# The second attention and its output projection: order of the sync queue, first row maxima through a partition-first scratch, first loads on ScalarE's queue, outputs split into fp16 and turned by DMA

## The chip, the cores and the metric

One core of one Trainium2 chip runs the whole program. The metric is device time in microseconds (us). The engines are TensorE (PE, with its weight loads PEld), VectorE (DVE), ScalarE (ACT), GpSimd (POOL) and SyncE (SP); SP issues DMAs, and its queue is written SPq in the rows.

## The reference

The input is `x` of 2048 tokens by 256. Six blocks follow one another: a routed low-rank block, a small attention, the routed block again, a mixture of experts, a second attention, and the mixture of experts again. Each takes the layer norm of `x` and adds its result to `x`. The change touches the second attention only:

```
x = x + _L1_attn_ref(_layernorm(x), Wqkv, Wo)     # 16 query heads and 4 key-value heads of 128, T = 2048
xq, xk, xv = split(x @ Wqkv);  xq, xk = rotary(xq), rotary(xk)
scores = einsum('bqhd,bkhd->bhqk', xq, xk) * 128 ** -0.5     # plus the causal mask
probs  = softmax(scores)
out    = einsum('bhqk,bkhd->bqhd', probs, xv).reshape(B, S, 2048) @ Wo
```

## The kernel before

The stages run one after another, each a block of five instruction streams that ends with a barrier. Three concern us: `qkv1` makes queries, keys and values and leaves them in DRAM; `attn1` does the attention of 16 heads; `wo1` multiplies its output by `Wo` and adds it to `x`. Every fp32 matrix product is done with fp16 pieces, a high one and a low one: `PRODUCT` names the three products of pieces that are summed.

**attn1.** Tokens come in 16 tiles of 128, and four tiles are a chunk of 512. Scores are held with keys on partitions and queries in columns. One head has 20 units (`Attn1Plan.units`): unit u is a chunk c of queries against a pair of key tiles, so that chunk c has 2c + 2 units and the last two of them lie on the causal diagonal. For each unit PE makes scores (L1756 to L1758), DVE adds the negated row maximum (L1692 and L1697), ACT takes the exponential twice, once as fp16 and once as fp32 (L1730), POOL subtracts to get the low piece (L1637), and three units later (`LAG`) PE multiplies by the values into the one accumulator `o_ps` (L1777 to L1779). When a chunk is complete, DVE divides by the sum (`put_out`, L1671 and L1675) into `att`, and PE waits for that before it starts the next chunk in `o_ps`.

**Row maxima.** An estimate of the maximum of each query is made one head ahead from the high pieces alone: PE makes 40 products per head with queries on partitions (L1742), DVE reduces them (L1656, L1661, L1666) to `mx`, four columns per chunk. Head 0 has its first 12 made before anything else (`FIRST`), the rest while units 0 to 5 run (`CATCH_UP`). The maxima stand on partitions but are wanted along columns, on all partitions. So `spread_row` writes them to DRAM (L1566: 512 pieces of 4 bytes, the scratch being ordered by token), waits, and reads them back as a broadcast (L1569) into `row`. POOL adds the causal mask of the diagonal tiles (`mask_row`, L1625) at units that `masked_after` lists.

**The order of the DMAs** is that of SP's program, which waits in order: after the first loads (L1578 to L1581) come row 0 of head 0, the values, row 1, the queries of head 1, rows 2 and 3; then for each head the queries two heads on, the rows of the next head, and the stores of `att` (`store`, L1573), which go as fp32 with tokens outermost to `att_scr`. PE asks at the start of head h for the queries of head h + 1 (L1792).

**wo1.** Eight loops, each of two token tiles. A tile of `att_scr` (1 MB) is loaded, PE turns its 16 heads (L1887, fp32), ACT and DVE split each turned group into fp16 pieces (L1852, L1864), PE multiplies (L1896, 48 matmuls a tile), DVE adds to `x` (L1872) and takes the statistics for the next norm. `program` opens the DRAM scratches (L1911 to L1916).

Of the kernel before, what the change touches and what calls it, by code (L numbers as in the profile page):

```python
# [16 lines left out]
F32 = mybir.dt.float32  # L17
F16 = mybir.dt.float16
# [5 lines left out]
P = 128  # L24
# [1426 lines left out]
class Attn1Plan:  # L1451
# [10 lines left out]
    GROUP = H1 // G1  # L1462

# [28 lines left out]
    @classmethod  # L1492
    def masked_after(cls, h, u):

        first = ((0, 1), (2, 2), (6, 3))
        later = ((1, 0, 2), (8, 0, 3), (12, 1, 0), (16, 1, 1))
        early = [(h, c) for v, c in first if h == 0 and v == u]
        return early + [(h + d, c) for v, d, c in later if v == u and 0 < h + d < H1]


def attn1(nc, k, a):
# [4 lines left out]
    with ExitStack() as stack:  # L1506
# [6 lines left out]
        row = m.sb("row", [P, T])  # L1513
        rowm = m.sb("rowm", [P, CHUNKS, CT, P])
# [6 lines left out]
        att = m.sb("att", [P, CHUNKS, CT, D1])  # L1521
# [11 lines left out]
        row_out = m.sem("row_out")  # L1533
# [8 lines left out]
        o_used = m.sem("o_used")  # L1542
        stored = [m.sem(f"stored{c}") for c in range(CHUNKS)]
# [3 lines left out]
        def _(sp):  # L1547
# [34 lines left out]
            spread_row(0, 0)  # L1582
            load_v(0)
            spread_row(0, 1)
            load_q(1)
            for c in range(2, CHUNKS):
                spread_row(0, c)
            for h in range(H1):
                if h + 2 < H1:
                    if h > 0:  # L1590
                        sp.wait_ge(scored, h * PU)
                    load_q(h + 2)
                if h + 1 < H1:
                    spread_row(h + 1, 0)
# [414 lines left out]
```

## Time and profile before

| what | us |
|---|---|
| median of 3 runs (2298.33 to 2299.76) | 2299.29 |
| the profiled execution's own time | 2294.79 |
| its span | 2293.0 |
| PE busy in the span | 2001.3 (87%) |
| DVE, ACT, POOL busy | 1703.0, 1142.3, 913.2 |
| matmuls of wo1 (L1896), 768 of them | 2002.9 to 2118.9 |

Times in rows count from the start of the span. attn1 lies between about 1037 and 1988 us and wo1 between about 1988 and 2120. Busy time of PE is modelled with overlapping matmuls: the mean of one is its latency, and how often one starts is read from the timeline. "Idle before" and what follows the arrow say what ended the wait. PEclk is the granted clock, 1.00 being 2.4 GHz and 0.50 being 1.2 GHz.

### The profile page before, as it was taken

Reading aid. Unit: us, or ns where it says so; the run is one execution under the profiler, and the core shown is the slowest. Engines: PE = TensorE matmul, PEld = TensorE weight load, DVE = VectorE, ACT = ScalarE, POOL = GpSimd, SP = SyncE. Lnnn points to the kernel's source line nnn. Section 1 sums busy time; section 2 is a strip of 40 time slices with the busy share of each in tenths; the row PEclk is TensorE's granted clock in tenths of the full one; section 3 lists DMA queues with packets and bytes.
Section 4 is the critical chain, followed back from the end, with each engine's and each line's share of the span. In section 5 each row is a group of like instructions: output and inputs, shape, how many; then the busy total and the mean of one; then the engine's idle time right before and its main releaser. Section 6 shows DMA issues by size and latency. Waiting matters only on the chain. (4 is left out here: it accounts for less than half of the span.)

```text
span 2293.0 us, 45394 instructions
## 1 busy us (share of the span) xinstructions
PE 2001.3 (87%) x17344; PEld 1240.1 (54%) x17344; DVE 1703.0 (74%) x3584; ACT 1142.3 (50%) x1674; POOL 913.2 (40%) x790
## 2 busy tenths in 40 slices
PE   4669999998469979982899999999999999899898
PEld 3323333334445544440566666666666666688565
DVE  6569989984775668882888888888888887443665
ACT  1315666686325323330466666666666666532332
POOL 0000000000204426661577777777777777500122
PEclk8659999999769989995999999999999999999799
DMA  1240000000220014444323333234222232132000
GB/s 49 49 66 1 2 1 2 1 2 8 69 92 1 1 24 138 138 139 103 74 66 66 56 84 66 57 57 93 57 57 57 57 61 47 64 135 110 1 19 19
DMA packets 164988, 125.45 MB, mean 55 GB/s; under 512 B 61612, under 2 KB 147004, under 8 KB 159936
## 3 DMA queue, kind: packets, MB, share of 16 engines
q1 hardware_dynamic: 164800, 122.89, 21.8%
q8 instruction: 124, 2.03, 0.5%
q14 instruction: 64, 0.52, 0.2%
HBM read 76.06 MB, written 46.53 MB: 53 GB/s over the span
## 5 line engine op out<-in xcount | busy, mean ns | idle before, releaser
L1637 POOL TENSOR_TENSOR attn_low<-attn_prob,attn_high 128x1024 f16<-128x1024 f32 (+2 forms) x448 | 604.3, 1368 | 231.9 <-ACT attn_prob L1730 230.8
L1730 ACT ACTIVATE attn_high<-attn_shift 128x1024 f16<-128x1024 f32 (+2 forms) x448 | 320.8, 716 | 364.4 <-DVE attn_shift L1697 329.7
L1777 PE MATMUL attn_o_ps<-attn_v,attn_high 128*128 128x129 f16 x2176 | 388.6, 219 | 33.3 <-DVE attn_att L1675 25.5
L816 DVE TENSOR_REDUCE attn_part<-attn_ring_ps 128x1 f32<-128x512 f32 (+3 forms) x640 | 348.7, 602 | 65.0 <-PE attn_ring_ps L891 53.2
L1778 PE MATMUL attn_o_ps<-attn_v,attn_high 128*128 128x128 f16 x2176 | 388.7, 221 | 0.0
L1779 PE MATMUL attn_o_ps<-attn_v,attn_low 128*128 128x129 f16 x2176 | 387.8, 218 | 0.0
L1661 DVE TENSOR_REDUCE attn_part<-attn_max_ps 128x1 f32<-128x512 f32 x384 | 262.3, 685 | 115.7 <-PE attn_max_ps L1742 115.7
L878 ACT ACTIVATE attn_prob<-attn_score_ps 128x1024 f32<-128x1024 f32 (+3 forms) x320 | 269.5, 897 | 122.8 <-PE attn_score_ps L936 67.3
L1697 DVE TENSOR_TENSOR attn_shift<-attn_score_ps,attn_row 128x1024 f32<-128x1024 f32 (+3 forms) x384 | 308.5, 817 | 21.0 <-PE attn_score_ps L1758 19.8
L1730 ACT ACTIVATE attn_prob<-attn_shift 128x1024 f32<-128x1024 f32 (+2 forms) x448 | 315.9, 705 | 0.0
L1777 PEld LDWEIGHTS attn_o_ps<-attn_v,attn_high 128*128 128x128 f16 x2176 | 209.7, 96 | 77.7 <-issue 47.3
L1742 PE MATMUL attn_max_ps<-attn_kk,attn_q 128*128 128x512 f16 (+3 forms) x640 | 225.6, 354 | 29.0 <-DMA attn_kk<-qk_scr 12.4
L1756 PE MATMUL attn_score_ps<-attn_q,attn_kk 128*128 128x512 f16 (+3 forms) x640 | 223.5, 349 | 27.1 <-DMA attn_q<-qk_scr 27.1
L905 PE MATMUL attn_ring_ps<-a_ks,a_qs 48*128 48x512 f16 (+3 forms) x640 | 206.5, 370 | 34.7 <-POOL attn_mx L784 22.9
L1131 POOL TENSOR_TENSOR f_hid_pieces<-f_hid,f_hid_pieces 128x512 f16<-128x512 f32 x72 | 83.1, 1157 | 383.9 <-ACT f_hid_pieces L1212 383.3
L1757 PE MATMUL attn_score_ps<-attn_q,attn_kk 128*128 128x512 f16 (+3 forms) x640 | 223.5, 349 | 0.0
L1758 PE MATMUL attn_score_ps<-attn_q,attn_kk 128*128 128x512 f16 (+3 forms) x640 | 223.4, 349 | 0.0
L1778 PEld LDWEIGHTS attn_o_ps<-attn_v,attn_high 128*128 128x128 f16 x2176 | 210.7, 97 | 22.9 <-issue 0.5
L1779 PEld LDWEIGHTS attn_o_ps<-attn_v,attn_low 128*128 128x128 f16 x2176 | 214.4, 99 | 0.0
L1241 PE MATMUL f_h_ps<-f_xT,w 128*128 128x512 f16 x864 | 202.2, 385 | 0.0
L298 POOL TENSOR_TENSOR gw<-f_gw_raw,gw 128x16 f16<-128x16 f32 x1 | 0.2, 218 | 466.9 <-ACT f_gw_raw L293 466.9
L905 PEld LDWEIGHTS attn_ring_ps<-a_ks,a_qs 48*128 48x128 f16 x640 | 56.0, 95 | 180.2 <-DVE attn_part L816 146.7
(214 smaller groups left out, 3310.2 us busy)
## 6 DMA issues: line engine op xcount, KB each, us to landing
qk_scr<-qkv_qk SPq DMA_DIRECT2D x80, 256.0 KB, 2.8
attn_row<-row_scr SPq DMA_DIRECT2D x64, 256.0 KB, 4.3
att_scr<-attn_att SPq DMA_DIRECT2D x64, 256.0 KB, 4.9
wo_att<-att_scr SPq DMA_DIRECT2D x16, 1024.0 KB, 4.8
attn_q<-qk_scr SPq DMA_DIRECT2D x15, 1024.0 KB, 9.3
v_scr<-qkv_v SPq DMA_DIRECT2D x16, 256.0 KB, 3.2
attn_v<-v_scr SPq DMA_DIRECT2D x8, 512.0 KB, 11.3
a_qs<-q_scr SPq DMA_DIRECT2D x12, 256.0 KB, 9.2
```

What stands on the lines that cost most here:

```text
L816: dve.tensor_reduce(part[:, qt, h, kc:kc + 1], ring_ps[:, i % BANKS, 0:w], AX.X, ALU.max) \
L878: act.activation(prob[:, u % plan.RING, 2 * pair:2 * pair + 2, off:CHUNK], score_ps[:, pair, :, off:CHUNK], ACT.Exp, scale=SCALE).then_inc ...
L905: ins = pe.matmul(out[:, 0:w], qs[rows, 2 * g + h // 2, qt * P:(qt + 1) * P], ks[rows, g // 2, kc * CHUNK:kc * CHUNK + w], start=True, sto ...
L1637: ins = pool.tensor_tensor(low[:, u % plan.RING, s, off:CHUNK], prob[:, u % 2, s, off:CHUNK], high[:, u % plan.RING, s, off:CHUNK], ALU.su ...
L1661: dve.tensor_reduce(part[:, qt, kc:kc + 1], max_ps[:, n % 2, 0:w], AX.X, ALU.max) \
L1697: ins = dve.tensor_tensor(shift[:, u % 2, s, off:CHUNK], score_ps[:, u % 2, s, off:CHUNK], bcast(row[:, c * CHUNK + off:(c + 1) * CHUNK].r ...
L1730: ins = act.activation(out, shift[:, u % 2, s, off:CHUNK], ACT.Exp, scale=SCALE)
L1742: pe.matmul(max_ps[:, n % 2, 0:w], q[:, h % plan.QUERIES, 0, qt * P:(qt + 1) * P], kk[:, h // plan.GROUP % 2, 0, kc * CHUNK:kc * CHUNK + w ...
L1756: pe.matmul(out, keys[:, 0, :], queries[:, 0, :], start=True, stop=False)
L1777: pe.matmul(o_ps[:, t, 0:VO], ph, vh, start=start, stop=False, skip_group_check=True)
L1778: pe.matmul(o_ps[:, t, 0:D1], ph, vl, start=False, stop=False, skip_group_check=True)
L1779: ins = pe.matmul(o_ps[:, t, 0:VO], pl, vh, start=False, stop=(kp == 2 * c + 1 and s == 1), skip_group_check=True)
```

## The change

In attn1 the spreading of a row is cut in two, `send_row` and `read_row`, and SP's program is written out in the order in which its waits are due to end, with other DMAs between a send and its read. For the first two chunks of head 0 the maxima are written partition by partition (128 pieces of 16 bytes) to a scratch of their own and read back in that order into `row_first`; DVE and POOL read it with a stride. The queries of head 1 and the values of the first group are issued by ACT at the start of the stage; PE asks for head 1's queries at unit 6 of head 0. `masked_after` places two of head 1's masks later in head 0.

Each finished chunk of outputs is now rounded to fp16 by ACT (`round_out`), its rest is made by POOL (`subtract_high`), SP turns both pieces with one DMA transpose within SBUF (`turn`, 128x1024 fp16) and stores the turned pieces (`store`) to `attT_scr`, with the head's dimension outermost. `att` has two buffers where it had four, and DVE waits for the subtraction two outputs before, where it waited for a store.

wo1 turns nothing any more. It loads the pieces by chunk, four heads at a time (1 MB each, two chunks buffered), and PE multiplies 768 times in straight code, into eight banks; ACT has no work, and DVE only the sum and the statistics.

```diff
     def masked_after(cls, h, u):
 
-        first = ((0, 1), (2, 2), (6, 3))
-        later = ((1, 0, 2), (8, 0, 3), (12, 1, 0), (16, 1, 1))
-        early = [(h, c) for v, c in first if h == 0 and v == u]
-        return early + [(h + d, c) for v, d, c in later if v == u and 0 < h + d < H1]
+        if h == 0:
+            at = ((0, 0, 1), (2, 0, 2), (6, 0, 3), (15, 1, 0), (18, 1, 1))
+        else:
+            at = ((1, h, 2), (8, h, 3), (12, h + 1, 0), (16, h + 1, 1))
+        return [(head, c) for v, head, c in at if v == u and head < H1]
...
-            def spread_row(h, c):
-
-                at = slice(c * CHUNK, (c + 1) * CHUNK)
+            def send_row(h, c):
+
                 sp.wait_ge(mx_ready, h * CHUNKS + c + 1)
-                sp.dma_start(a["row_scr"][h:h + 1, at].rearrange("o (t p) -> p (o t)", p=P),
-                             mx[:, CT * c:CT * c + CT], allow_slow_non_contiguous=True).then_inc(row_out, 16)
-                sp.wait_ge(row_out, 16 * (h * CHUNKS + c + 1))
-                sp.dma_start(row[:, at], bcast(a["row_scr"][h:h + 1, at], [P, CHUNK])).then_inc(row_in[c], 16)
+                if h == 0 and c < plan.STEPPED:
+                    sp.dma_start(a["first_scr"][c, :, :], mx[:, CT * c:CT * c + CT]).then_inc(row_out[c % 2], 16)
+                else:
+                    sp.dma_start(a["row_scr"][h:h + 1, c * CHUNK:(c + 1) * CHUNK].rearrange("o (t p) -> p (o t)", p=P),
+                                 mx[:, CT * c:CT * c + CT], allow_slow_non_contiguous=True) \
+                      .then_inc(row_out[c % 2], 16)
+
+            def read_row(h, c):
+
+                sp.wait_ge(row_out[c % 2], 16 * (CHUNKS // 2 * h + c // 2 + 1))
+                if h == 0 and c < plan.STEPPED:
+                    sp.dma_start(row_first[:, c, :, :].rearrange("k p t -> k (p t)"),
+                                 bcast(a["first_scr"][c:c + 1, :, :].rearrange("o p t -> o (p t)"), [P, CHUNK])) \
+                      .then_inc(row_in[c], 16)
+                else:
+                    at = slice(c * CHUNK, (c + 1) * CHUNK)
+                    sp.dma_start(row[:, at], bcast(a["row_scr"][h:h + 1, at], [P, CHUNK])).then_inc(row_in[c], 16)
+
+            def turn(h, c):
+
+                sp.wait_ge(att_low, h * CHUNKS + c + 1)
+                if h > 0:
+                    sp.wait_ge(stored[c], 16 * h)
+                sp.dma_start_transpose(attT[:, c, :, :].rearrange("p e (t q) -> p (e t) q", q=P),
+                                       att_pieces[:, c, :, :, :].rearrange("p e t d -> p (e t d)")) \
+                  .then_inc(att_turned[c], 16)
 
             def store(h, c):
-                sp.wait_ge(o_used, 1 + h * CHUNKS + c + 1)
-                sp.dma_start(a["att_scr"][c * CT:(c + 1) * CT, :, h * D1:(h + 1) * D1].rearrange("t p d -> p t d"),
-                             att[:, c, :, :]).then_inc(stored[c], 16)
+                sp.wait_ge(att_turned[c], 16 * (h + 1))
+                sp.dma_start(a["attT_scr"][c, :, h, :, :], attT[:, c, :, :]).then_inc(stored[c], 16)
...
-            spread_row(0, 0)
-            load_v(0)
-            spread_row(0, 1)
-            load_q(1)
-            for c in range(2, CHUNKS):
-                spread_row(0, c)
-            for h in range(H1):
+            for c in range(CHUNKS):
+                send_row(0, c)
+                read_row(0, c)
+            load_q(2)
+            turn(0, 0)
+            send_row(1, 0)
+            store(0, 0)
+            send_row(1, 1)
+            read_row(1, 0)
+            turn(0, 1)
+            read_row(1, 1)
+            store(0, 1)
+            send_row(1, 2)
+            turn(0, 2)
+            read_row(1, 2)
+            store(0, 2)
+            sp.wait_ge(weighed, plan.RING)
+            load_keys(1)
+            send_row(1, 3)
+            for h in range(1, H1):
+                more = h + 1 < H1
                 if h + 2 < H1:
-                    if h > 0:
-                        sp.wait_ge(scored, h * PU)
+                    sp.wait_ge(scored, h * PU)
                     load_q(h + 2)
-                if h + 1 < H1:
-                    spread_row(h + 1, 0)
-                if h > 0:
-                    store(h - 1, CHUNKS - 1)
+                if more:
+                    send_row(h + 1, 0)
+                read_row(h, CHUNKS - 1)
+                turn(h - 1, CHUNKS - 1)
                 if h % plan.GROUP == 0 and h + plan.GROUP < H1:
                     sp.wait_ge(weighed, plan.RING + h * PU)
                     load_keys(h // plan.GROUP + 1)
-                for c in range(CHUNKS - 1):
-                    store(h, c)
-                    if h + 1 < H1:
-                        spread_row(h + 1, c + 1)
+                if more:
+                    read_row(h + 1, 0)
+                    send_row(h + 1, 1)
+                store(h - 1, CHUNKS - 1)
+                turn(h, 0)
+                if more:
+                    read_row(h + 1, 1)
+                store(h, 0)
+                turn(h, 1)
+                if more:
+                    send_row(h + 1, 2)
+                store(h, 1)
+                if more:
+                    read_row(h + 1, 2)
+                turn(h, 2)
+                store(h, 2)
+                if more:
+                    send_row(h + 1, 3)
+            turn(H1 - 1, CHUNKS - 1)
             store(H1 - 1, CHUNKS - 1)
             for c in range(CHUNKS):
                 sp.wait_ge(stored[c], 16 * H1)
...
+
+            def subtract_high(h, c):
+                pool.wait_ge(att_high, h * CHUNKS + c + 1)
+                pool.tensor_tensor(att_pieces[:, c, 1, :, :], att[:, c % 2, :, :], att_pieces[:, c, 0, :, :],
+                                   ALU.subtract).then_inc(att_low, 1)
...
+                    if h > 0 and u == plan.LAG:
+                        subtract_high(h - 1, CHUNKS - 1)
+                    if plan.output_before(u) is not None:
+                        subtract_high(h, plan.output_before(u))
+            subtract_high(H1 - 1, CHUNKS - 1)
...
-                if h > 0:
-                    dve.wait_ge(stored[c], 16 * h)
-                dve.tensor_tensor(att[:, c, :, :], o_ps[:, :, 0:D1],
+                if h * CHUNKS + c >= 2:
+                    dve.wait_ge(att_low, h * CHUNKS + c - 1)
+                dve.tensor_tensor(att[:, c % 2, :, :], o_ps[:, :, 0:D1],
                                   bcast(inv[:, :].rearrange("p (t o) -> p t o", o=1), [P, CT, D1]), ALU.mult) \
                    .then_inc(o_used, 1)
...
                                             rowm[:, c, t:t + 2, :], ALU.add)
                     spans = [(s, off + P) for s, off in spans if off + P < CHUNK]
                 for s, off in spans:
+                    if h == 0 and c < plan.STEPPED:
+                        ins = dve.tensor_tensor(
+                            shift[:, u % 2, s, off:CHUNK].rearrange("k s (t p) -> k s t p", p=P),
+                            score_ps[:, u % 2, s, off:CHUNK].rearrange("k s (t p) -> k s t p", p=P),
+                            bcast(row_first[:, c, :, off // P:CT].rearrange("k (o p) t -> k o t p", o=1),
+                                  [P, s.stop - s.start, CT - off // P, P]), ALU.add)
...
+            act.dma_start(q[:, 1, :, :], a["qk1_scr"][1, :, :, :]).then_inc(q_in[1], 16)
+            for e, at in ((0, 0), (1, VL)):
+                act.dma_start(v[:, 0, :, at:at + D1], a["v1_scr"][:, :, e, 0:D1].rearrange("t p d -> p t d")) \
+                   .then_inc(v_in[0], 16)
             act.sem_inc(exped, 2)
+
+            def round_out(h, c):
+                act.wait_ge(o_used, 1 + h * CHUNKS + c + 1)
+                if h > 0:
+                    act.wait_ge(att_turned[c], 16 * h)
+                act.activation(att_pieces[:, c, 0, :, :], att[:, c % 2, :, :], ACT.Copy).then_inc(att_high, 1)
...
+                    if h > 0 and u == plan.LAG:
+                        round_out(h - 1, CHUNKS - 1)
+                    if plan.output_before(u) is not None:
+                        round_out(h, plan.output_before(u))
+            round_out(H1 - 1, CHUNKS - 1)
...
-                if h + 1 < H1:
+                if 0 < h < H1 - 1:
...
+                    if h == 0 and u == plan.CATCH_UP:
+                        pe.wait_ge(q_in[1], 16)
...
+        attT = m.sb("attT", [P, 2, H1, 2, CHUNK], F16)
+        out_ps = m.ps("out_ps", [P, 2, CT, CHUNK])
+        att_in = [[m.sem(f"att_in{b}{n}") for n in range(4)] for b in range(2)]
...
+            for c in range(CHUNKS):
+                if c >= 2:
+                    sp.wait_ge(done, (c - 1) * CT)
+                for n in range(4):
+                    heads = slice(n * HB, (n + 1) * HB)
+                    sp.dma_start(attT[:, c % 2, heads, :, :], a["attT_scr"][c, :, heads, :, :]) \
+                      .then_inc(att_in[c % 2][n], 16)
...
+            for t in range(TILES):
+                x = k.x[:, t, :]
+                dve.wait_ge(done, t + 1)
+                dve.scalar_tensor_tensor(out=x, in0=out_ps[:, t // CT % 2, t % CT, 0:D], scalar=1 / W_SCALE, in1=x,
+                                         op0=ALU.mult, op1=ALU.add).then_inc(used, 1)
+                dve.wait_ge(used, t + 1)
+                take_stats(dve, k, t)
...
+            for c in range(CHUNKS):
+                b = c % 2
+                if c >= 2:
+                    pe.wait_ge(used, (c - 1) * CT)
                 for n in range(4):
-                    pe.wait_ge(low, t * 4 + n + 1)
-                    for h in range(HB):
...
+                    pe.wait_ge(att_in[b][n], 16 * (c // 2 + 1))
+                    for j in range(CT):
+                        for h in range(n * HB, (n + 1) * HB):
+                            for step, (px, pw) in enumerate(PRODUCT):
+                                ins = pe.matmul(out_ps[:, b, j, 0:D], attT[:, b, h, px, j * P:(j + 1) * P],
+                                                wo[:, pw, h, :], start=(h == 0 and step == 0),
+                                                stop=(h == H1 - 1 and step == len(PRODUCT) - 1))
+                        if n == 3:
+                            ins.then_inc(done, 1)
...
+    a["first_scr"] = nc.dram_tensor("first_scr", (2, P, CT), F32, kind="Internal").ap()
     a["row_scr"] = nc.dram_tensor("row_scr", (H1, T), F32, kind="Internal").ap()
-    a["att_scr"] = nc.dram_tensor("att_scr", (TILES, P, H1 * D1), F32, kind="Internal").ap()
+    a["attT_scr"] = nc.dram_tensor("attT_scr", (CHUNKS, D1, H1, 2, CHUNK), F16, kind="Internal").ap()
```

## Rows read from the trace of the kernel before

**Rows 1.** busy time by stage: us, busy (count) of five engines, PEclk, DMA, GB/s
```profile
1037.00:1077.00 40.00, 5.44 (x13) 1.31 (x14) 6.88 (x22) 1.28 (x1) 2.17 (x5) 0.50 0.48 118
...
1400.00:1700.00 300.00, 288.01 (x3049) 203.98 (x3047) 257.15 (x536) 196.41 (x300) 228.06 (x172) 1.00 0.31 66
...
1985.00:2003.00 18.00, 8.01 (x64) 7.82 (x65) 4.50 (x8) 3.79 (x7) 1.27 (x3) 0.72 0.35 132
2003.00:2119.00 116.00, 113.24 (x993) 98.86 (x990) 48.60 (x89) 31.94 (x58) 0.00 (x0) 1.00 0.34 127
```

**Rows 2.** waits from 1037 to 1990 us: waiter, releaser, us, times, longest
```profile
PE attn_score_ps L1756 <- DMA attn_q<-qk_scr: 27.1, 1, 27.1
PE attn_o_ps L1777 <- DVE attn_att L1675: 25.5, 59, 1.6
```

**Rows 3.** timeline of SP's queue, start of the stage: start us, us, instruction
```profile
1045.11 0.38 SPq L1566 DMA_DIRECT2D row_scr<-attn_mx  x1
1054.46 0.33 SPq L1569 DMA_DIRECT2D attn_row<-row_scr  x1
1054.84 3.52 SPq L1554 DMA_DIRECT2D attn_v<-v_scr  x2
1058.40 2.08 SPq L1566 DMA_DIRECT2D row_scr<-attn_mx  x1
...
1069.01 0.43 SPq L1549 DMA_DIRECT2D attn_q<-qk_scr  x1
```

**Rows 4.** timeline of DVE, start of the stage
```profile
1050.56 0.17 DVE L1666 TENSOR_REDUCE attn_mx<-attn_part 128x4 f32<-128x16 f32 x1
...
1079.73 0.42 DVE L1692 TENSOR_TENSOR attn_shift<-attn_score_ps,attn_rowm 128x256 f32<-128x256 f32 x1 [0.33 <-PE attn_score_ps L1758]
...
1087.91 1.23 DVE L1697 TENSOR_TENSOR attn_shift<-attn_score_ps,attn_row 128x1024 f32<-128x1024 f32 x1
```

**Rows 5.** timeline of PE, start of the stage
```profile
1076.81 0.58 PE L1756 MATMUL attn_score_ps<-attn_q,attn_kk 128*128 128x512 f16 x1 [27.15 <-DMA attn_q<-qk_scr]
```

**Rows 6.** timeline of POOL, start of the stage
```profile
1058.63 1.15 POOL L1625 TENSOR_TENSOR attn_rowm<-attn_row,trio 128x512 f32<-128x512 f32 x1 [20.01 <-DMA attn_row<-row_scr]
```

**Rows 7.** timeline of POOL, one unit in two heads of the middle
```profile
1416.09 2.13 POOL L1637 TENSOR_TENSOR attn_low<-attn_prob,attn_high 128x1024 f16<-128x1024 f32 x1 [2.43 <-ACT attn_prob L1730]
...
1471.56 2.13 POOL L1637 TENSOR_TENSOR attn_low<-attn_prob,attn_high 128x1024 f16<-128x1024 f32 x1 [2.43 <-ACT attn_prob L1730]
```

**Rows 8.** groups by line and shape, 1190 to 1960 us: count, busy, mean ns
```profile
L1637 POOL TENSOR_TENSOR attn_low<-attn_prob,attn_high 128x512 f16<-128x512 f32 x55 | 63.7, 1159 | 41.7 <-ACT attn_prob L1730 41.4
...
L1730 ACT ACTIVATE attn_high<-attn_shift 128x512 f16<-128x512 f32 x55 | 34.6, 630 | 52.9 <-DVE attn_shift L1697 52.9
```

**Rows 9.** timelines of DVE and SP's queue, end of the stage
```profile
1987.44 0.69 DVE L1675 TENSOR_TENSOR attn_att<-attn_o_ps,attn_inv 128x512 f32<-128x512 f32 x1
...
1988.16 0.37 SPq L1573 DMA_DIRECT2D att_scr<-attn_att  x1
1991.91 0.94 SPq L1840 DMA_DIRECT2D wo_att<-att_scr  x2
```

**Rows 10.** timeline of PE, output projection: its start and last two loops
```profile
1996.88 6.16 PE L1887 MATMUL wo_turned_ps<-ident,wo_att 128*128 128x128 f32 x32 [9.69 <-DMA wo_att<-att_scr]
...
2093.25 10.64 PE L1896 MATMUL wo_out_ps<-wo,wo_attT 128*128 128x256 f16 x96
...
2108.25 10.64 PE L1896 MATMUL wo_out_ps<-wo,wo_attT 128*128 128x256 f16 x96
```

**Rows 11.** store of outputs (L1573, min/median/max), then DMA issues by line
```profile
DMA to landing us min/median/max: 2.3/4.9/11.2
...
wo_att<-att_scr SPq DMA_DIRECT2D x16, 1024.0 KB, 4.8
...
attn_v<-v_scr SPq DMA_DIRECT2D x8, 512.0 KB, 11.3
```

**Rows 12.** DMA from 1037 to 1140 us, 40 slices of 2.58 us
```profile
GB/s 91 256 407 61 0 0 0 110 244 156 0 0 12 95 383 19 0 0 0 0 0 1 0 0 0 108 1 0 0 0 15 193 311 0 3 12 147 375 236 182
```

More of the change, by code:

```diff
@@ L1462 @@
     GROUP = H1 // G1
+    STEPPED = 2
     @classmethod
@@ L1542, in attn1 @@
         o_used = m.sem("o_used")
+        att_high = m.sem("att_high")
+        att_low = m.sem("att_low")
+        att_turned = [m.sem(f"att_turned{c}") for c in range(CHUNKS)]
         stored = [m.sem(f"stored{c}") for c in range(CHUNKS)]
@@ L1696, in subtract_max @@
                 for s, off in spans:
[L1697 to L1700 removed]
+                    if h == 0 and c < plan.STEPPED:
+                        ins = dve.tensor_tensor(
[3 more added lines that the diff above has]
+                                  [P, s.stop - s.start, CT - off // P, P]), ALU.add)
+                    else:
+                        ins = dve.tensor_tensor(
+                            shift[:, u % 2, s, off:CHUNK], score_ps[:, u % 2, s, off:CHUNK],
+                            bcast(row[:, c * CHUNK + off:(c + 1) * CHUNK].rearrange("p (o t) -> p o t", o=1),
+                                  [P, s.stop - s.start, CHUNK - off]), ALU.add)
                 ins.then_inc(shifted, 1)
@@ L1835, in _ @@
         def _(sp):
-            with sp.Fori(0, TILES // 2) as i:
-                for b in range(2):
-                    t = i * 2 + b
-                    sp.wait_ge(turned, (i + 1) * 8)
-                    sp.dma_start(att[:, b, :, :].rearrange("p h d -> p (h d)"),
-                                 a["att_scr"][bass.ds(t, 1), :, :].rearrange("o p c -> (o p) c")) \
-                      .then_inc(att_in[b], 16)
-        @block.scalar
-        def _(act):
-            with act.Fori(0, TILES // 2) as i:
-                for b in range(2):
-                    t = i * 2 + b
-                    act.wait_ge(used, t + 1)
-                    for n in range(4):
-                        act.wait_ge(turned, 8 + t * 4 + n + 1)
-                        act.activation(attT[:, b, 0, n * HB:(n + 1) * HB, :].rearrange("p h t -> p (h t)"),
-                                       turned_ps[:, n, :], ACT.Copy).then_inc(high, 1)
+            for c in range(CHUNKS):
[5 more added lines that the diff above has]
+                      .then_inc(att_in[c % 2][n], 16)
@@ L1891, in multiply @@
-            def multiply(i, b):
-                t = i * 2 + b
-                pe.wait_ge(low, 4 + (t + 1) * 4)
-                pe.wait_ge(used, t + 1)
-                for step, (h, (px, pw)) in enumerate(product(range(H1), PRODUCT)):
-                    ins = pe.matmul(out_ps[:, b, 0:D], attT[:, b, px, h, :], wo[:, pw, h, :], start=(step == 0),
-                                    stop=(step == H1 * len(PRODUCT) - 1))
-                ins.then_inc(done, 1)
-            with pe.Fori(0, TILES // 2) as i:
-                for b in range(2):
-                    turn(i, b)
-                for b in range(2):
-                    multiply(i, b)
+                    pe.wait_ge(att_in[b][n], 16 * (c // 2 + 1))
```

51 lines of the change are left out of this document (9 added, 42 removed).

## Prediction

> **What bounds the kernel now.** I read the busy time by stage first [rows 1], then the waits of the attention stage [rows 2], then the timelines of its two edges and of one middle head. Three stretches matter. From 1037 to 1077 us PE works 5.44 us of 40: the stage starts. From 1137 to 1985 us it is the bound: 288 us busy of every 300, with DVE at 257, POOL at 228 and ACT at 196, and its longest wait there is the short handshake at the output accumulators, part of the 25.5 us in 59 waits [rows 2]. From 1985 to 2119 us the output projection starts late and then is PE's again.
>
> At the start PE waits once, 27.1 us, for a DMA into `q` [rows 2]. The reader should follow this on SP's queue [rows 3]: the first row maxima are sent at 1045.11, SP stands until 1054.46 for them to come back, issues the values (3.5 us), and only at 1058.40 sends row 1, whose maxima DVE had finished at 1050.7 [rows 4]. The load of head 1's queries leaves at 1069.01, and PE starts scoring at 1076.81 [rows 5]. So three things queue one behind the other, none of which needs the other.
>
> **The start, after the change.** The queries of head 1 and the values leave on ScalarE's queue when the stage begins, and PE asks for head 1's queries only at unit 6. What is late next is row 0. Its maxima are ready at 1045.1 (when SP sends them) [rows 3], plus a delay d, since 2 MB more now share the DMA engines with the first loads; d is 0 to 5 us, the upper end being those 2.1 MB at the 407 GB/s of the busiest slice of this start [rows 12], all ahead of the first loads; they start together and share, and only the first half of them is needed for the first maxima, so I take 2. The write of 128 pieces of 16 bytes is not in the trace: bounds are 2.3 us, the shortest 256 KB store [rows 11], and 9.35 us, today's write of 512 pieces of 4 bytes (1045.11 to 1054.46); nearest is the median store of 512 larger pieces, 4.9, with a quarter of the pieces here, so 4.0. The broadcast read back takes 1054.46 to 1058.63 [rows 3, 6], that is 4.2, and POOL's masking 1.15. So 1045.1 + 2 + 4.0 + 4.2 + 1.15 = 1056.5, against DVE's first subtraction at 1079.73 now [rows 4]: 23 us earlier. Row 1 is ready at 1050.7 + 2, and in place 8.2 later at 1060.9; unit 2 wants it 8.2 us after unit 0 (1087.91 less 1079.73), at 1064.7, so it isn't late. The rest of head 0 keeps its shape: rows 2 and 3 still go by the slow write, and DVE's maxima pace the catch-up. With d of 5 and the write at 9.35, row 0 is in at 1064.8 and row 1 at 1073.4: 14.5 us gained. With 0 and 2.3: 27 us. The strided reads of the two stepped rows touch a handful of instructions and I price them at nothing (at twice their time, some 5 us).
>
> The Trainium skill (DMA: Bandwidth & Descriptors, section on issuing engines that are not separate DMA queues) says that DMAs from several engines run on the same 16 DMA engines and interleave, and that a second issuer saves only the sequencer's time. It speaks against the ScalarE part: by it the 2 MB could cost the first loads their full share, d = 5, and the start would give 20 instead of 23, the sum 2251. No row here has a ScalarE queue.
>
> **The middle.** Per head, ACT gains four roundings of 128x512 (0.63 us, the row of that shape) and POOL four subtractions (1.16) [rows 8]; 64 of each are 40 and 74 us. They lie where those engines wait: a head lasts 55.5 us (1416.09 to 1471.56, the same unit of two heads), and POOL has about 13.3 of them free, ACT 19 (228 and 196 of 300) against 4.6 and 2.5 asked [rows 1, 7]. Between POOL's subtraction and PE's use of it lie three units, so a delay of 1.2 us isn't seen. I put 0 on it; bounds are -5 (row waits on POOL in head 0 that shrink) and +74, if no cover held. DVE's new wait is for an output two before: behind it are the score subtractions that ACT and then PE need, but that subtraction was issued six or more units earlier.
>
> The transpose by DMA is the unknown. SP does turn, then store, four times a head in order, and behind each waiting store stand row reads and sends. Call T the time from SP's issue to landing of one (256 KB). The trace has no transpose; the nearest rows are plain 256 KB stores, 2.3 to 11.2, and the value load, 512 KB in 256-byte pieces, 11.3 [rows 11]. Half of that, 5.7, has the like size of piece and I take it. Four T make 23 of 55.5 us, so rows, each wanted half a head after its maxima, aren't late. The upper bound is 11.3, the value load itself.
>
> The Trainium skill (VectorE: DVE Perf Modes, the three transpose paths) gives 1309 ns for one 128x128 block by DMA; eight blocks one after another would be an estimated 10.5 us, and the sum below would end 4.8 us later, at 2253. Its page Advanced Engine Details and Errata (X-Bar Transpose) has transposes as fast as plain DMAs, which is the range of the store row.
>
> **The end of the stage and the projection.** Now: DVE's last output ends at 1988.13, the store leaves at 1988.16, the next stage's load at 1991.91, PE starts at 1996.88 [rows 9, 10]. After: ACT 0.63 and POOL 1.16 with hand-overs, 1990.1; T = 5.7, 1995.8; the store and the stage change as now (3.75), 1999.6; the first 1 MB as now (4.97), 2004.5. That is 7.7 us later. Then 768 matmuls in a row without turning on PE: 96 take 10.64 with the tail of one, so 0.109 apiece, 83.9. The granted clock is 0.72 in the 18 us around the start [rows 1], that is partly the 1.2 GHz level after the idle time; I add 2.5 (bounds 0 and 5). PE ends at 2090.9; today the last group ends at 2108.25 + 10.64 = 2118.9 [rows 10]. So 28 us are gained: the 8 loops of 15.0 lose the 4.5 us each in which PE turns, 36, and the edge gives back 8. T at 2.3 makes it 31, at 11.3 it makes 22. Loads: 1 MB is wanted each 48 matmuls, 5.2 us, and lands in 4.8 alone; two chunks are asked at once, so they overlap. The DVE tail per tile is unchanged.
>
> **Sum.** -23 + 0 - 28 = -51. The profiled execution took 2294.79 (span 2293.0 and 1.8 around it), so 2243.8; the median of the runs is 4.5 higher, so I say 2248.
>
> **Rivals.**
> 1. The start gives little: the small write costs what the wide one does and ScalarE's loads delay the first. -14.5 and -28: 2257. For it: the trace has no small write that is cheap. Against: the wait of 27.1 was for `q`, which leaves the queue in any case. 0.14.
> 2. The projection becomes bound by its loads: 16.8 MB at the 127 GB/s that this stage moved [rows 1] take 132 us, so it ends at 2004.5 + 132, 18 later than now, and with the start -5: 2294. Against: those 127 were paced by PE, and one load alone already lands at 218 GB/s. 0.06.
> 3. Slower: the sync queue becomes the bound. Each head needs 4T and about 4 us of issues on SP in order; beyond 55.5 us every row comes later, and PE waits for rows. Sixteen heads times (4T + 4 - 55.5) eat the 51 us from T = 13.7; at T = 15 the price is 136 us: 2384. For it: the row write shows that a DMA of 4-byte pieces takes 9 us for 2 KB [rows 3], and a transpose of fp16 handles elements of 2. Against: at that pace per piece a single transpose would take over a millisecond, far outside any use; T would have to lie above every row of 256 and 512 KB in this stage. 0.08.
> 4. POOL's and ACT's new work isn't hidden, as POOL is at three quarters already: up to +74, so 2322; a tenth of it would be 2256. Slower from 51 of the 74. 0.04.
>
> **Numbers.** Forecast 0.68. What this measurement can tell from no change is about 0.2%, 4.6 us. Faster: the forecast, rival 1 and most of rival 2, 0.88; same 0.03; slower 0.09. The range: all bounds on the good side (27 + 31 + 5 and no loss at the low clock) give 2234; the poor ends of start and edge (14.5 + 22) with 8 us of unhidden work give 2271.
>
> **What would show it.** Start: no wait of PE on a load of `q`, the first score subtraction near 1057, a row write of about 4 us. Middle: heads still 55.5 us apart, POOL near 84% busy, no row wait on POOL beyond head 0. Edge: turn to landing near 6 us and PE's first projection matmul near 18 us after the last weighing. Projection: 84 to 87 us of matmuls without gaps. The forecast is wrong if the transposes take over 13 us, if heads grow longer, or if PE waits for `attT` in the projection.

## The result and the profile after

The changed kernel takes 2268.2 us (median of 4 runs, 2260.1 to 2270.7) against 2299.5 for the kernel before, measured together with it: ratio 0.9854, 95% interval 0.9838 to 0.9871. The time lies in the range that was given, but 20 us above the 2248 that was forecast: 31 us were gained of 51. Its profiled execution took 2266.2, the span 2264.4.

First the busy time by stage after the change (us; busy time and count of PE, PEld, DVE, ACT, POOL; granted clock, DMA share, GB/s), to be laid beside [rows 1]:

```profile
1041.00:1081.00 40.00, 20.38 (x77) 7.51 (x78) 22.94 (x53) 7.16 (x12) 8.91 (x11) 0.63 0.47 118
...
1400.00:1700.00 300.00, 282.41 (x2972) 199.00 (x2970) 247.43 (x519) 199.85 (x314) 242.37 (x189) 0.99 0.69 83
...
1988.00:2006.00 18.00, 3.68 (x39) 2.99 (x40) 0.88 (x2) 0.63 (x1) 2.25 (x4) 0.62 0.44 154
2006.00:2091.00 85.00, 84.72 (x761) 74.98 (x759) 13.03 (x31) 0.00 (x0) 0.00 (x0) 0.98 0.42 172
```

PE works 20 us of the first 40 in place of 5, and the projection is matmuls almost without a gap. But in the middle PE falls from 288 to 282 of 300 and DVE from 257 to 247, and ACT and POOL, which have more to do now, rise only to 200 and 242. No engine became the bound. And the DMA share rose from 0.31 to 0.69 while the bytes rose only from 66 to 83 GB/s.

The start, by the timelines of SP's queue (the first line from the kernel before, for its begin; the rest after), then ACT's queue, then DVE (start, us):

```profile
1037.34 0.36 SPq L1578 DMA_DIRECT2D attn_q<-qk_scr  x1
```

```profile
1041.46 0.36 SPq L1606 DMA_DIRECT2D attn_q<-qk_scr  x1
...
1052.21 0.33 SPq L1574 DMA_DIRECT2D first_scr<-attn_mx  x1
1058.42 0.33 SPq L1584 DMA_DIRECT2D attn_row_first<-first_scr  x1
1058.79 0.43 SPq L1574 DMA_DIRECT2D first_scr<-attn_mx  x1
1061.60 0.32 SPq L1584 DMA_DIRECT2D attn_row_first<-first_scr  x1
```

```profile
1041.47 0.40 ACTq L1798 DMA_DIRECT2D attn_q<-qk_scr  x1
1041.89 9.94 ACTq L1800 DMA_DIRECT2D attn_v<-v_scr  x2
```

```profile
1063.07 0.43 DVE L1762 TENSOR_TENSOR attn_shift<-attn_score_ps,attn_rowm 128x256 f32<-128x256 f32 x1 [3.87 <-POOL attn_rowm L1685]
1063.41 1.32 DVE L1768 TENSOR_TENSOR attn_shift<-attn_score_ps,attn_row_first 128x384 f32<-128x384 f32 x2
```

The stage begins at 1041.5, 4.1 us later than in the profile before (1037.3, the same load), from stages that nobody changed; in the runs below it begins anywhere from 1036.7 to 1044.6, so I count this as chance. From there the first subtraction comes after 21.6 us against 42.4. The small write of row 0 takes 6.2 us (1052.21 to 1058.42), that of row 1 2.8 (1058.79 to 1061.60). The first goes out while the values, issued on ScalarE's queue, are still landing (at 1056.5 and 1058.7); sp_loads below takes these loads away.

The 64 output multiplications of DVE bracket the middle. Their group before and after, then the end of the stage on SP's queue, the first matmuls of the projection, and their group:

```profile
L1675 DVE TENSOR_TENSOR attn_att<-attn_o_ps,attn_inv x64: 690/691/692, 1100.9 to 1987.4; 128x512 f32<-128x512 f32 x64
```

```profile
L1745 DVE TENSOR_TENSOR attn_att<-attn_o_ps,attn_inv x64: 691/691/692, 1086.4 to 1990.3; 128x512 f32<-128x512 f32 x64
```

```profile
1992.89 1.23 SPq L1596 DMA_TRANSPOSE attn_attT<-attn_att_pieces  x1
1995.95 0.32 SPq L1602 DMA_DIRECT2D attT_scr<-attn_attT  x1
```

```profile
2004.20 2.10 PE L1955 MATMUL wo_out_ps<-wo,wo_attT 128*128 128x256 f16 x9 [14.18 <-DMA wo_attT<-attT_scr]
```

```profile
L1955 PE MATMUL wo_out_ps<-wo,wo_attT 128*128 128x256 f16 x768 | 86.5, 277 | 14.2 <-DMA wo_attT<-attT_scr 14.2
```

From first to last output are 903.9 us; before they are 886.5. So the balance of the two profiled executions is: 4.1 lost ahead of the stage, 18.7 gained up to the first output (44.9 after the stage's begin, was 63.6), 17.4 lost between first and last output, 31.0 gained from there to the end of the projection (2118.9 before, 2090.7 after). That is 28.2, and the spans differ by 28.6. **The prediction's 0 for the middle is what failed.**

The waits of the middle (1137 to 1985 us), first one line from the kernel before, then after:

```profile
DVE attn_inv L1671 <- remote: 2.2, 2, 1.2
```

```profile
PE attn_o_ps L1870 <- DVE attn_att L1745: 24.5, 51, 3.1
...
DVE attn_part L1731 <- remote: 11.6, 4, 3.5
...
ACT attn_high L1818 <- remote: 5.0, 1, 5.0
...
DVE attn_inv L1741 <- remote: 4.7, 2, 2.7
...
DVE attn_shift L1774 <- remote: 1.9, 2, 1.2
```

The handshake at the accumulators costs as much in total as before [rows 2], though its longest wait is now 3.1 us for 1.6. What grew is "remote", 23.2 us in 9 waits where it was 2.2 in 2: the wait ended with a signal for which no instruction is found that had just ended. The next rows show one place where a signal comes late, on DVE, on PE, on SP's queue, and as busy time. (Here the row of DVE still names PE, because a later product of the same line had ended at 1301.68.)

```profile
1299.92 0.42 DVE L1726 CUSTOM_DVE_ANT_0 attn_max_ps<-attn_max_ps,attn_mask_w 128x256 f32<-128x256 f32 x1
1300.26 0.14 DVE L1726 DVE_READ_ACCUMULATOR2_ANT attn_part<- 128x1 f32 x1
1303.16 0.69 DVE L1731 TENSOR_REDUCE attn_part<-attn_max_ps 128x1 f32<-128x512 f32 x1 [2.75 <-PE attn_max_ps L1835]
```

```profile
1300.44 0.38 PE L1835 MATMUL attn_max_ps<-attn_kk,attn_q 128*128 128x512 f16 x1
```

```profile
1291.85 0.58 SPq L1576 DMA_DIRECT2D row_scr<-attn_mx  x1
1294.28 0.32 SPq L1602 DMA_DIRECT2D attT_scr<-attn_attT  x1
1302.94 0.32 SPq L1589 DMA_DIRECT2D attn_row<-row_scr  x1
```

```profile
1295.40:1297.90 2.50, 2.50 (x19) 1.29 (x17) 2.47 (x5) 1.74 (x3) 2.50 (x2) 1.00 0.56 61
1297.90:1300.40 2.50, 2.03 (x28) 1.69 (x28) 2.50 (x5) 1.36 (x3) 2.05 (x2) 1.00 0.02 0
1300.40:1302.90 2.50, 2.50 (x31) 1.87 (x30) 0.00 (x1) 2.16 (x3) 1.49 (x2) 1.00 0.04 7
1302.90:1305.40 2.50, 1.82 (x10) 0.48 (x7) 2.24 (x3) 0.39 (x1) 2.46 (x2) 1.00 0.48 70
```

DVE reduces a product that PE finished at 1300.82, and begins at 1303.16. Meanwhile the DMA engines move next to nothing for five microseconds, though the row write sent at 1291.85 is still out: SP reads the row back at 1302.94, as soon as that write has landed, and 0.2 us later DVE goes on. In the trace's record of semaphores, the product's signal is written at 1303.1, that is 2.3 us late.

The trace's DMA packets say more about this place. The 512 pieces themselves have all gone by 1294.0, at 9 ns each; the landing comes nine microseconds behind them. In between the store issued at 1294.28 ends, its last four packets, some 4 us each, only at 1299.7 to 1299.9, and then no packet starts until 1302.8. So the pieces' own packets are not what fills the DMA share. From 1137 to 1900 us the 4-byte packets make 0.03 of a share of 0.70; what grew is the others (a packet of 256 bytes takes 55 ns on average, one of 8 KB 1.10 us; in small_rows below it is 26 ns and 0.49 us).

I counted, for the stage's PE instructions of 1130 to 2070 us, the signals recorded over 0.8 us after the matmul that sends them ended: 16 of 1201 before, 69 of 1179 after. It is a count for comparison, since some records are missing and then the next one was taken: 10 of the 16 and 45 of the 69 can be paired with a record of their own, and the latest of those comes 3.7 us late. In rows_twice, whose stage lasts beyond 2070 us, the count is of 901 and takes signals up to 8 us late; with later ones it is 165.

### The profile page after: what moved, and what is told of

Its sections match the earlier page's. It is cut to its first block and busy times, and to the rows that moved or that the text cites. A ratio compares the mean times of both kernels' runs of the same rounds, so it can differ in the third digit from the quotient of the medians.

```text
span 2264.4 us, 44662 instructions
## 1 busy us (share of the span) xinstructions
PE 1980.6 (87%) x17088; PEld 1213.7 (54%) x17088; DVE 1665.9 (74%) x3520; ACT 1139.1 (50%) x1674; POOL 983.9 (43%) x854
## 5 line engine op out<-in xcount | busy, mean ns | idle before, releaser
L1774 DVE TENSOR_TENSOR attn_shift<-attn_score_ps,attn_row 128x1024 f32<-128x1024 f32 (+1 forms) x376 | 304.1, 823 | 23.5 <-PE attn_score_ps L1851 17.8
L905 PE MATMUL attn_ring_ps<-a_ks,a_qs 48*128 48x512 f16 (+3 forms) x640 | 210.2, 380 | 33.5 <-POOL attn_mx L784 23.2
L953 PE MATMUL attn_o_ps<-attn_prob,a_v_aug 128*32 128x512 f32 (+3 forms) x1280 | 154.7, 557 | 0.2 <-ACT attn_oT L868 0.2
## 6 DMA issues: line engine op xcount, KB each, us to landing
f_wqkv_raw<-in_wqkv SPq DMA_DIRECT2D x1, 3072.0 KB, 10.6
```

What stands on the lines that cost most here:

```text
L1774: ins = dve.tensor_tensor(shift[:, u % 2, s, off:CHUNK], score_ps[:, u % 2, s, off:CHUNK], bcast(row[:, c * CHUNK + off:(c + 1) * CHUNK].r ...
```

## The experiments

"Middle" is the time from the first to the last output multiplication, read from the group as above; "late" is that count.

| kernel | ratio to before, 95% interval | middle, us | late |
|---|---|---|---|
| before | | 886.5 | 16 |
| after | 0.9854 (0.9838 to 0.9871) | 903.9 | 69 |
| plain_turn | 0.9837 (0.9819 to 0.9855) | 908.1 | 60 |
| turn_twice | 0.9930 (0.9905 to 0.9954) | 920.0 | 76 |
| before_turns | 1.0230 (1.0213 to 1.0248) | 942.2 | 32 |
| old_start | 0.9923 (0.9906 to 0.9940) | 906.9 | 60 |
| small_rows | 0.9725 (0.9707 to 0.9742) | 876.7 | 0 |
| small_rows_before | 0.9885 (0.9866 to 0.9904) | 876.5 | 0 |
| rows_twice | 1.1499 (1.1459 to 1.1539) | 1296.6 | 109 |
| turned_rows | 0.9722 (0.9706 to 0.9739) | 877.0 | 0 |
| add_512x4 | 1.0096 (1.0071 to 1.0121) | 962.7 | 150 |
| add_512x16 | 0.9672 (0.9654 to 0.9690) | 877.1 | 0 |
| add_128x4 | 0.9760 (0.9738 to 0.9782) | 896.6 | 35 |
| sp_loads | 0.9652 (0.9631 to 0.9673) | 877.0 | 0 |

The last four were measured where the kernel before took 2309.6; the others where it took 2299 to 2302. So totals are compared only within a group, and across groups the middles. Each middle is that of one execution. Totals of the changed kernel alone spread by 10.6 us, so a few microseconds between two long middles mean nothing.

### First four: is it the transposes?

**plain_turn.** 

> The changed kernel with each of the 64 transposes by DMA replaced by a plain copy of the same 256 KB between the same two tiles: the pieces are not turned, so the projection gets untransposed heads; all else stays, ScalarE's roundings and GpSimd's subtractions too. Theory A (the transposes on the DMA engines hold back the compute engines, which stand up to 3.5 us with their inputs ready): from the first to the last output of the stage 886 to 890 us in place of 903.9, no stalls over 1.5 us of VectorE with its input ready, 2251 us in all. Rival B (the added work of ScalarE and GpSimd): 904 and 2268. Rival C (rows come late because SP's queue now holds turn and store in order): the same waits as far as a plain copy lands as late as a transpose, so 904 and 2268 if it lands in 4 us or more, about 895 and 2259 if in 2.

```
-                sp.dma_start_transpose(attT[:, c, :, :].rearrange("p e (t q) -> p (e t) q", q=P),
-                                       att_pieces[:, c, :, :, :].rearrange("p e t d -> p (e t d)")) \
+                sp.dma_start(attT[:, c, :, :].rearrange("p e q -> p (e q)"),
+                             att_pieces[:, c, :, :, :].rearrange("p e t d -> p (e t d)")) \
```

2265.1 us, middle 908.1: the stalls stay. Theory A falls for the turning. The landings (min/median/max) of the copy, then, from the changed kernel, of the transpose:

```profile
DMA to landing us min/median/max: 2.2/3.0/11.0
```

```profile
DMA to landing us min/median/max: 3.0/3.7/11.7
```

**turn_twice.** 

> The changed kernel with a second transpose of 256 KB behind each of the 64 (63 of them): it turns a tile of zeros into a tile that nobody reads, and nobody waits for it but the next such transpose. Theory A: the stalls grow with the transposes, the stretch from first to last output goes from 904 to 921 or more, 2285 us or more. Rival B: 904 and 2268. Rival C: four more issues of 1.3 us on SP a head, and the store that stands behind: 904 to 908, 2268 to 2272.

2283.7 us, middle 920.0. By itself this would have spoken for A; with plain_turn it says only that more DMA traffic makes the stalls worse.

**before_turns.** 

> The kernel before with a transpose of 256 KB of zeros, which nobody reads, behind each store of the stage (63 of them): the transposes alone, without the new work of ScalarE and GpSimd and without the new order on SP. Theory A: from the first to the last output 886.5 becomes some 904, so 2316 us against 2299. Rival B: 887 and 2300. Rival C: 63 issues of 1.3 us on SP ahead of row writes that have half a head of time: 887 to 890, 2300 to 2303.

2354.0 us, a middle of 942.2: far more than any theory gave. The waits of SP's queue and of POOL in it:

```profile
SPq L1573 <- DMA row_scr<-attn_mx: 538.4, 52, 13.4
SPq L1584 <- DMA attn_idleT<-attn_idle: 37.9, 14, 5.0
```

```profile
POOL attn_rowm L1636 <- DMA attn_row<-row_scr: 113.3, 28, 10.3
```

In the old order SP stands 10.4 us behind each row write and can issue nothing else meanwhile. With a transpose in the same order POOL waits 113.3 us for rows. This is the mechanism of the prediction's rival 3 (a queue that runs late), in the kernel before. That the new order of the queue avoids it is read from the changed kernel, where POOL has no such wait in the middle; no edit changes the order alone.

**old_start.** 

> The changed kernel with its start undone: head 1's queries and the values again on SP's queue between the rows, TensorE waits for those queries before it scores, all rows of head 0 by the wide write of 4-byte pieces. The trace of the changed kernel puts 18.7 us on the start up to the first output: 2287 us if all of that is lost again and nothing else moves. If part of the loss in the middle belongs to the start (rows of heads 1 and 2 that run behind because head 0 starts earlier): the middle shrinks below 904 and the total stays under 2283.

2284.5 us. The first output comes 62.2 us after the stage's begin, near the 63.6 of before, and the middle is 906.9: the start is worth 16 to 17 us, the loss in the middle isn't its doing.

### Next four: the row write

**small_rows.** 

> The changed kernel with every row of maxima written as 128 pieces of 16 bytes in place of 512 pieces of 4 bytes (the order within a row is not restored, so each query has another query's maximum subtracted); SP's order, the transposes, ScalarE's and GpSimd's work stay. Theory D, formed after the first four runs (each write of 512 pieces of 4 bytes ends in 2 to 4 us in which no DMA packet ends and TensorE's signals reach the other engines late, and it does so more often where other DMAs are in flight beside it, as they now are): from first to last output 886 to 890 in place of 903.9, no late signals of over 1.5 us, 2248 to 2253 us in all. Rivals A and B (the outputs' DMA traffic of whatever kind, or the added work of ScalarE and GpSimd): 904 and 2264 to 2268.

```
-                    sp.dma_start(a["row_scr"][h:h + 1, c * CHUNK:(c + 1) * CHUNK].rearrange("o (t p) -> p (o t)", p=P),
+                    sp.dma_start(a["row_scr"][h:h + 1, c * CHUNK:(c + 1) * CHUNK].rearrange("o (p t) -> p (o t)", p=P),
                                  mx[:, CT * c:CT * c + CT], allow_slow_non_contiguous=True) \
```

2237.7 us. Its output group, its busy time in 300 us of the middle, and the row write's issues (KB each, median us to landing):

```profile
L1745 DVE TENSOR_TENSOR attn_att<-attn_o_ps,attn_inv x64: 690/691/692, 1085.6 to 1962.3; 128x512 f32<-128x512 f32 x64
```

```profile
1400.00:1700.00 300.00, 289.58 (x3091) 206.72 (x3090) 257.92 (x546) 207.41 (x328) 250.32 (x196) 1.00 0.37 85
```

```profile
row_scr<-attn_mx SPq DMA_DIRECT2D x62, 2.0 KB, 2.2
```

Nothing but how a write of 2 KB is cut (and with it the order of the maxima in a row) was changed, and 27.2 us of the middle are gone; no wait is "remote", PE is at 289.6 of 300, and the DMA share falls from 0.69 to 0.37 with the same GB/s. Rivals A and B fall. The landing of the write is shorter too (2.2 us), so this run alone doesn't tell late rows from late signals. From the second head on, the first outputs of two heads lie 55.5 us apart, the last two 53.7; in the changed kernel it is up to 60.9.

**small_rows_before.** 

> The kernel before with every row of maxima written as 128 pieces of 16 bytes (order within a row not restored). Theory D: the few heads of 56.7 us in it go to 55.5, 2 to 4 us; and the start, where SP waits twice for such a write before it issues the values and head 1's queries, gains twice the difference of the writes (9.35 less some 4), about 10 us: 2286 to 2290 against 2299.5. Rivals A and B: only the start's 10.

2273.4 us, a middle of 876.5: the kernel before lost 10.0 us to the same write. (Which part of it was late signals isn't shown: there POOL also waits 4.8 us for rows, in 2 waits.) With small rows the two kernels have the same middle within 0.2 us, though only one turns outputs and has ScalarE's and GpSimd's added work: these cost nothing there. In the start it gains 13.2 us (first output 50.4 us after the stage's begin).

**rows_twice.** 

> The changed kernel with each write of 512 pieces of 4 bytes issued a second time into another scratch that nobody reads (62 more); nobody waits for it but the next of its kind. Theory D: the stalls about double, 904 becomes 918 to 925, 2282 to 2290 us. Rivals A and B: 904 to 908 and 2268 to 2272.

2650.7 us, some twenty times the loss expected. The direction is D's, the size isn't a doubling: on SP the waits for row writes are 313.5 us in 28, and 187.7 in 21 for the added writes, so rows also came late. It doesn't separate the stalls from late rows; add_512x4 does so better.

**turned_rows.** 

> The changed kernel with the maxima turned on VectorE (a 128x32 transpose of 32x32 blocks behind each reduction, 64 of them) so that a row leaves as 16 pieces of 128 bytes in the right order, four small DMAs a row; the partition-first scratch and the strided reads of head 0 are gone. Theory D: the middle goes to 886 to 890, and head 0 loses its strided reads (1.95 us against 1.22): 2243 to 2251 us. Rivals A and B: only head 0's few us, 2262 to 2268. What speaks against it: 64 more VectorE instructions of some 0.2 us, and 192 more issues on SP.

```
+                for b in range(4):
+                    sp.dma_start(a["row_scr"][h, c * CHUNK:(c + 1) * CHUNK].rearrange("(t b i) -> b t i", b=4, i=32)[b],
+                                 mxT[32 * b:32 * b + CT, c, :]).then_inc(row_out[c % 2], 16)
...
+                    dve.transpose(mxT[:, c, :], mx[:, c, :]).then_inc(mx_ready, 1)
```

2236.7 us, 6 below the range expected (it left out the 10 us that the kernel before lost too): a full use of the small write, with the rows in their right order. The middle is 877.0; head 0 is 1.9 us shorter than with strided reads (first output 43.0 us after the stage's begin, was 44.9 in the changed kernel and in small_rows).

### Last four: pieces or size, and ScalarE's loads

**add_512x4.** 

> The run that turns the rows on VectorE (2236.7 us) with, behind each row's send, a write of the same maxima as 512 pieces of 4 bytes into a scratch that nobody reads; nobody waits for it but the next of its kind. Theory D (this write by itself stops DMA packets and delays TensorE's signals): the stalls return, the middle goes from 877 to 900 or more, 2260 us or more. Rival (what was lost in the changed kernel was the lateness of rows that waited for this write): nobody waits now, 2237 to 2241.

```
...
+                sp.dma_start(a["again_scr"][h:h + 1, c, :].rearrange("o (t p) -> p (o t)", p=P),
+                             mx[:, c, 0:CT], allow_slow_non_contiguous=True).then_inc(again_out, 16)
```

2329.8 us, 1% slower than before. Output group, busy time in the middle, and waits:

```profile
L1745 DVE TENSOR_TENSOR attn_att<-attn_o_ps,attn_inv x64: 691/691/693, 1087.5 to 2050.2; 128x512 f32<-128x512 f32 x64
```

```profile
1400.00:1700.00 300.00, 273.02 (x2775) 188.82 (x2773) 236.73 (x505) 188.59 (x291) 228.57 (x176) 0.97 0.85 77
```

```profile
DVE attn_part L1729 <- remote: 46.1, 14, 5.6
...
POOL attn_rowm L1683 <- DMA attn_row<-row_scr: 6.1, 3, 4.3
```

Nobody needs this data, and the middle is 85.7 us longer than in turned_rows, with 150 late signals. SP, though, does wait for it: it stands 88.1 us, in 14 waits, behind an added write before it issues the next. What comes of that is small: in the middle POOL waits for rows 6.1 us, and no other engine waits for a DMA. So the loss is the write's own, all but a few microseconds.

**add_512x16.** 

> The same with 512 pieces of 16 bytes. Theory D1, the number of pieces does it: as with 512 pieces of 4 bytes, 2260 us or more. Theory D2, their size of 4 bytes does it: no late signals, 2237 to 2241 us (64 more issues on SP).

2235.0 us. The same count of pieces, four times the bytes; output group and busy time in the middle:

```profile
L1745 DVE TENSOR_TENSOR attn_att<-attn_o_ps,attn_inv x64: 691/692/693, 1088.9 to 1966.0; 128x512 f32<-128x512 f32 x64
```

```profile
1400.00:1700.00 300.00, 289.12 (x3082) 205.87 (x3079) 262.57 (x568) 206.99 (x327) 251.51 (x196) 1.00 0.43 85
```

The middle is 877.1, no signal is late. D1 falls.

**add_128x4.** 

> The same with 128 pieces of 4 bytes. Theory D1, the number of pieces: 2237 to 2241 us. Theory D2, the size: late signals again, about a quarter of the loss that 512 pieces of 4 bytes bring, so 2242 us or more.

2256.4 us, middle 896.6, 35 late signals. Its wait for rows:

```profile
POOL attn_rowm L1683 <- DMA attn_row<-row_scr: 7.4, 1, 7.4
```

A quarter of the pieces brings 19.6 us, near a quarter of 85.7 (21.4). By the totals of the three runs measured together, which include the start, it is 21.4 of 94.8. D2 holds in its direction: pieces of 4 bytes do harm, at either count. That each piece has a price isn't shown. Of the 19.6 us, 8.1 lie in the second head, where the late row is, and seven heads in the middle of the stage last 55.5 us, as without the added write (counted between the last outputs of two heads).

**sp_loads.** 

> The run that turns the rows on VectorE with head 1's queries and the values back on SP's queue, in the places of the kernel before (values behind row 0, queries behind row 1); TensorE still waits for those queries only at unit 6. If ScalarE's loads delayed the first maxima by 3 us and row 0's write (6.7 us in place of 2.9) as the trace reads: row 0 is in place 6 us earlier, 2229 to 2233 us against 2236.7. Rival: the values' issue of 3.5 us on SP delays row 1, or they land too late for the first weighing: 2236 to 2240.

2229.6 us, ratio 0.9652 (0.9631 to 0.9673), the fastest here and below both kernels. SP's queue and DVE's first subtraction at its start:

```profile
1039.16 0.36 SPq L1599 DMA_DIRECT2D attn_q<-qk_scr  x1
...
1047.49 1.29 SPq L1575 DMA_DIRECT2D row_scr<-attn_mxT  x4
1049.67 0.34 SPq L1582 DMA_DIRECT2D attn_row<-row_scr  x1
1050.06 3.31 SPq L1563 DMA_DIRECT2D attn_v<-v_scr  x2
```

```profile
1054.87 0.42 DVE L1761 TENSOR_TENSOR attn_shift<-attn_score_ps,attn_rowm 128x256 f32<-128x256 f32 x1 [0.41 <-POOL attn_rowm L1682]
```

The first subtraction comes 15.7 us after the stage's begin (21.6 in the changed kernel), row 0's write takes 2.2 us, the first output comes 36.0 us after the begin against 43.0 in turned_rows: the loads on ScalarE's queue cost 7 us, they gave nothing. (In turned_rows, with these loads on ScalarE's queue, row 0's write takes 6.7 us. Of the runs measured together with sp_loads, add_512x16 has the same middle and takes 5.4 us more.)

## Why the prediction was right and wrong

That the time lies in the range is partly luck. The middle lost 17.4 us where the range's poor end allowed 8, and the sum stayed inside because the start and the edge didn't come out poor as well. And by the prediction's own sign (wrong "if heads grow longer") its middle failed: heads of 55.5 us grew to as much as 60.9.

**The start: right in kind.** The first subtraction came 20.8 us sooner after the stage's begin, where 23 were forecast; by the first output it is 18.7. The delay d from shared DMA engines was 3.0 (I took 2 of 0 to 5), the small write of row 0 6.2 (4.0 of 2.3 to 9.35), both for one reason that sp_loads shows: the loads of ScalarE's queue were in flight beside them (without them 0.6 and 2.2, with rows in pieces of 128 bytes). The strided reads, priced at nothing, took 1.32 for two of 128x384 against 0.88 with contiguous rows, and 1.9 us of the first output. "ScalarE's queue" was taken for a gain and is a loss of 7; what gained was that PE no longer waits for head 1's queries before it scores, and that the first rows come back early. The Trainium skill (DMA: Bandwidth & Descriptors, section on issuing engines that are not separate DMA queues) spoke against this part, and the trace agrees: the saved sequencer time was 3.5 us [rows 3], and ACT's own issue of the same load took 9.94.

**The middle: wrong, +17.4 for 0.** The failed step is "I put 0 on it". The argument behind it had two ways to lose time, added work that isn't hidden and rows that come late, and took the moved DMAs themselves to cost nothing. Rows weren't late, T was even smaller (median 3.7 for 5.7), and the added work of ScalarE and GpSimd was hidden, all as forecast. What I did not price is what the row write does to others while it is out. [rows 3] shows it as 9.35 us during which SP waits; I read that as latency of 2 KB. In the changed kernel the time after such a write is also one in which DMA packets stop and PE's signals come late. The write was worth 10.0 us of the middle even before, where SP issued nothing behind it. The new order sends turns, stores and loads beside 62 such writes, and the price rises to 27.2. That more traffic beside it raises the price is read from before (10.0), after (27.2) and turn_twice (43.3 above small_rows), not from one edit that changes the overlap alone.

**ScalarE and GpSimd: right.** 876.7 against 876.5 with both kernels' rows small. DVE's wait for an output two before appears in no list.

**The edge and the projection: right, 31.0 for 28.** The matmuls took 86.5 us (forecast 83.9 and 2.5), PE's wait for the first load 14.2. The last turn leaves at 1992.9 and has landed by 1996.0, 3.1 us in place of 5.7. Where two rules of the Trainium skill differed, Advanced Engine Details and Errata (X-Bar Transpose: as fast as plain) holds within 0.7 us: 3.7 for the transpose, 3.0 for the copy of the same tile; the 10.5 estimated from VectorE: DVE Perf Modes (the three transpose paths) doesn't.

**The rivals.** 1 (a poor start) happened for 4 of its 8.5 us, by the first output. 2 (projection bound by loads) did not: loads land in 8.1 us (median), PE has no gap. 3 was real in the old order (before_turns) and did not happen in the new. 4 did not happen. The rival that did, lateness caused by a 2 KB write, was none of them.

## What to carry to other kernels

When all engines of a stage slow down together and none is the bound, lay the DMA share beside the GB/s. Here the share rose from 0.31 to 0.69 with few more bytes, and fell back to 0.37 when a write of 2 KB was cut in larger pieces. The harm is seen not in that write's own packets but in those of the other transfers, which take longer beside it. A write in pieces of 4 bytes was here not a latency to hide but a load on the whole core; turning the few values first (0.2 us on VectorE) and writing 128 bytes at a time took it away. Before moving DMAs so that they overlap, ask what was alone on the DMA engines until now.

## What the runs showed of the hardware

A write to DRAM in 4-byte pieces cost others time: 64 writes of 512 pieces added 85.7 us, 64 of 128 pieces 19.6, 64 of 512 pieces of 16 bytes 0.1. In the place shown the pieces have gone 2 us after the issue, the landing comes 11 us after it, hardly any DMA moves data in the last 5 us of that (share 0.02 to 0.04), and a signal of PE reaches VectorE 2.3 us late while PE, ACT and POOL go on. In the whole stage such signals come up to 3.7 us late. The Trainium skill (DMA: Bandwidth & Descriptors, Specifications) puts a read-modify-write below 512 bytes; here 16 and 128 bytes cost nothing that can be seen, 4 bytes do. By what path a DMA write holds up a semaphore signal between two engines, no run shows; that stays open, as does why some heads are spared.
